# A graph, attention and slice network layer on one core: two stages become one unrolled stage

### What does this kernel compute?

```python
edge_index = jnp.stack([src, dst])
xn = _layernorm(x, axis=-1)
x = x + gnn(xn, edge_index, W1, b1, W2, b2) + mix(xn[None], wq, wk, wv, wo, ...)[0]
x = x + ffn(_layernorm(x, axis=-1)[None], ...)[0]

# gnn: deg counts the incoming edges and the loop
deg_inv_sqrt = jnp.where(deg > 0, jax.lax.rsqrt(deg), 0.0)
norm = deg_inv_sqrt[src] * deg_inv_sqrt[dst]
h = x @ W1
msgs = h[src] * norm[:, None]
out = jax.ops.segment_sum(msgs, dst, num_segments=num_nodes) + b
# mix: k and v are normalised per head, no softmax
kv = jnp.einsum('bhsd,bhse->bhde', layer_norm(k), layer_norm(v)) / S
ga = jnp.einsum('bhsd,bhde->bhse', q, kv)
```

### What does the change do?

The two stages become one, `prepare_and_project`, in which every engine steps through slots k = 0, 1, 2, ... written out in full. In slot k the statistics are those of tile k, the transpose that of tile k - 1, the key and value projection that of tile k - 2, the square sums those of tile k - 3, the normalisation and the head sums those of tile k - 4. The work of the old first stage is dealt out over the slots: the indirect loads of rows and edges to slots 2 to 6, the turning of edges to 9 to 12, the degrees to 11 to 14, the logit weights to 15 to 22.

- The normalisation of x moves from VectorE to ScalarE (a scale and a shift, the shift made on GpSimd).
- The two powers of a tile, one for its row and eight for its heads, become one power of nine columns, of which the heads belong to the tile three earlier.
- The features by W1 are kept in float32 in SBUF and scaled and split from slot 15 on, at most three tiles in a slot.
- An edge outside its group of five gets a place that no iota holds, so that no mask is made or multiplied; the key becomes target times 25 plus source tile. The coverage flag comes from the sum of the degrees.
- The copy of the third stage reads its PSUM result with a stride of 25 instead of runs of five.

```diff
-        for phase in (prepare, attention_stats, build_and_convolve, general,
+        for phase in (prepare_and_project, build_and_convolve, general,
...
+        early = [
+            ("kv", Wkv, t["wkvT"].rearrange("(k p) n -> p k n", p=128)),
+            ("first", first_i, t["firsts"].partition_broadcast(BL)),
+            ("W1", W1, t["W1"].rearrange("(k p) n -> p k n", p=128)),
+            ("b1c", b1c, t["b1"].rearrange("(p a) -> p a", a=1)),
+            ("b1", b1B, t["b1"].partition_broadcast(BL)),
+        ]
...
+        KV, TP, HB, SMALL, AC, BIG = [0, 1, 2], 3, 4, 5, 6, 7
+        ROW, TOP, DEG = 128, 256, 400
+        SPLIT_AT = 15
...
+        def projected(k):
+            return max(0, min(NB, k - 3 if k < 20 else k - 2 if k < 24 else k - 1))
...
+        def split(k):
+            return max(0, min(3 * (k + 1 - SPLIT_AT), projected(k - 1)))
...
+            def powers(k):
+                lo_, hi_ = (0 if k >= 3 else 2 * HEADS), (2 * HEADS + 1 if k < NB else 2 * HEADS)
+                if k < NB:
+                    pool.wait_ge(ve_r, k + 1)
+                if k >= 3:
+                    pool.wait_ge(ss_r, k - 2)
+                if k >= 4:
+                    pool.wait_ge(xn_r, min(NB, k - 3))
+                if k >= 7:
+                    pool.wait_ge(kv_r, k - 6)
+                pool.tensor_tensor(rw[:, k % 4, lo_:hi_], pw[:, k % 3, lo_:hi_],
+                                   s.half[0:BL, 0:1].to_broadcast([BL, hi_ - lo_]), ALU.pow).then_inc(pow_r, 1)
+            def shifts(i):
+                pool.wait_ge(pow_r, i + 1)
+                pool.tensor_scalar(shift[:, i % 4:i % 4 + 1], mv[:, i % 4, 0:1], rw[:, i % 4, 2 * HEADS:], -1.0,
+                                   ALU.mult, ALU.mult).then_inc(shift_r, 1)
...
+            for k in range(NB + 3):
+                if k < NB:
+                    variance(k)
+                powers(k)
+                if k < NB:
+                    shifts(k)
+                if k == 0:
+                    pool.iota(row0, pattern=[[1, BL], [0, 2]], base=0, channel_multiplier=0).then_inc(ident_r, 1)
+                    pool.memset(s.loT[:, :, WB:WP], -1.0).then_inc(spread, 1)
+                    pool.memset(s.keyT[:, :, WB:WP], -1.0).then_inc(spread, 1)
+                if k == 1:
+                    pool.wait_ge(norm_sb, 1)
+                    pool.tensor_tensor(norm, norm, s.plus[:, 0:1], ALU.pow).then_inc(norm_pow, 1)
+                if k == 2:
+                    pool.wait_ge(rows_at, 1)
+                    rows_of(0)
+                    rows_of(1)
+                    rows_of(2)
+                if k == 3:
+                    rows_of(3)
+                    rows_of(4)
+                if k == 4:
+                    pool.wait_ge(edges_at, 1)
+                    edges_of(0)
+                    edges_of(1)
+                if k == 5:
+                    edges_of(2)
+                    edges_of(3)
+                if k == 6:
+                    edges_of(4)
+                if k == 8:
+                    pool.wait_ge(got["temp"], 16)
+                    pool.tensor_scalar(temp, temp, 0.1, 5.0, ALU.max, ALU.min).then_inc(clipped, 1)
+                if k in (13, 14):
+                    pool.wait_ge(deg_sb, 1)
+                    cols = slice(0, 13) if k == 13 else slice(13, NB)
+                    pool.tensor_tensor(s.dinvN[:, cols], s.dinvN[:, cols],
+                                       s.half[0:BL, 0:1].to_broadcast([BL, cols.stop - cols.start]), ALU.pow).then_inc(dinv_r, 1)
...
+            def split_low(i):
+                dve.wait_ge(hi_r, i + 1)
+                dve.scalar_tensor_tensor(s.h1[:, i, HID:2 * HID], hraw[:, i, :], s.dinvN[:, i:i + 1], s.h1[:, i, 0:HID],
+                                         ALU.mult, ALU.subtract).then_inc(lo_r, 1)
...
-                dve.tensor_copy(src[:, cols], pair[:, :, 0]).then_inc(divided, 1)
-            link(dve.tensor_scalar(low_ok, loc, 0.0, None, ALU.is_ge))
-            link(dve.scalar_tensor_tensor(valid, loc, float(W), low_ok, ALU.is_lt, ALU.mult))
-            dve.tensor_reduce(vsum, valid, AX.X, ALU.add).then_inc(counted, 1)
-            dve.scalar_tensor_tensor(locm, loc, 1.0, valid, ALU.add, ALU.mult).then_inc(masked, 1)
-            link(dve.scalar_tensor_tensor(keym, hi, float(W), loc, ALU.mult, ALU.add))
-            dve.scalar_tensor_tensor(keym, keym, 1.0, valid, ALU.add, ALU.mult).then_inc(masked, 1)
-            for j in range(W):
-                dve.tensor_scalar(L[:, :, j], locT, float(j), None, ALU.is_equal).then_inc(hot, 1)
...
+                dve.tensor_scalar(loc[:, q * SLOTS:(q + 1) * SLOTS], pair[:, :, 1], t5[:, q:q + 1], float(W),
+                                  ALU.subtract, ALU.min).then_inc(loc_done, 1)
...
+            for k in range(NB + 5):
+                if k < NB:
+                    statistics(k)
+                    aggregate(k)
+                if k == 0:
+                    dve.wait_ge(thr, 1)
+                    link(dve.tensor_copy(t5, t5_i))
+                    dve.wait_ge(got["kv"], 16)
+                    kv3 = Wkv.rearrange("p k (h d) -> p (k h) d", d=HD)
+                    m3 = mean.rearrange("p k h -> p (k h)")
+                    link(dve.tensor_reduce(m3, kv3, AX.X, ALU.add))
+                    link(dve.tensor_scalar(m3, m3, -1.0 / HD, None, ALU.mult))
+                    dve.tensor_tensor(kv3, kv3, bc(m3, HD), ALU.add).then_inc(centred, 1)
+                if k == 1:
+                    dve.wait_ge(got["first"], 16)
+                    first_counts(range(3))
+                if k == 2:
+                    first_counts(range(3, NQ))
+                    link(dve.tensor_scalar(rowf, n1, 1.0, 0.0, ALU.subtract, ALU.max))
+                    dve.tensor_copy(row_i, rowf).then_inc(rows_at, 1)
+                if k == 4:
+                    dve.wait_ge(sc_row, 1)
+                    for j in range(KC):
+                        dve.tensor_tensor(W1[:, j, :], W1[:, j, :], bank(s, SMALL, 128, ROW, HID), ALU.mult).then_inc(W1_r, 1)
+                if k >= 3 and k - 3 < NB:
+                    square_sums(k - 3)
+                if k >= 4 and k - 4 < NB:
+                    normalise(k - 4)
+                for i in halves(k):
+                    split_low(i)
...
+                    dve.scalar_tensor_tensor(keym, loc, float(NB), hi, ALU.mult, ALU.add).then_inc(masked, 1)
+                if k in (10, 11):
+                    a, n = (0, 300) if k == 10 else (300, NW - 300)
+                    if k == 10:
+                        dve.wait_ge(loc_r, 2)
+                        dve.wait_ge(iota_r, 1)
+                    dve.tensor_tensor(L[:, a:a + n, :], bc(locT.unsqueeze(2)[:, a:a + n, 0], W),
+                                      s.iotaW[:, 0:W, 0].unsqueeze(1).to_broadcast([128, n, W]), ALU.is_equal).then_inc(hot, 1)
+                if k == 12:
...
+            def normal(i):
+                act.wait_ge(shift_r, i + 1)
+                if i >= 3:
+                    act.wait_ge(tp_r, i - 2)
+                act.activation(xn[:, i % 3, :], xin[:, i % U, :], ACT.Identity, bias=shift[:, i % 4:i % 4 + 1],
+                               scale=rw[:, i % 4, 2 * HEADS:]).then_inc(xn_r, 1)
...
+            def features(i):
+                act.wait_ge(hmm_r, i + 1)
+                act.activation(hraw[:, i, :], bank(s, HB, BL, 0, HID), ACT.Copy).then_inc(h_r, 1)
+            def split_high(i):
+                act.wait_ge(h_r, i + 1)
+                act.activation(s.h1[:, i, 0:HID], hraw[:, i, :], ACT.Copy, scale=s.dinvN[:, i:i + 1]).then_inc(hi_r, 1)
...
+            for k in range(NB + 4):
+                if 1 <= k <= NB:
+                    normal(k - 1)
+                if 2 <= k < NB + 2:
+                    squares(k - 2)
+                if 1 <= k <= NB:
+                    turned_over(k - 1)
+                for i in projects(k):
+                    features(i)
+                if k == SPLIT_AT:
+                    act.wait_ge(dinv_r, 2)
+                for i in halves(k):
+                    split_high(i)
+                if k == 1:
+                    act.wait_ge(got["ln"], 16)
...
+            for k in range(NB + 4):
+                if 2 <= k < NB + 2:
+                    if k == 2:
+                        pe.wait_ge(centred, 1)
+                    project_kv(k - 2)
+                if 1 <= k <= NB:
+                    turn(k - 1)
+                for i in projects(k):
+                    if i == 0:
+                        pe.wait_ge(W1_r, KC)
...
+                if k == 9:
+                    pe.wait_ge(xy_kept, 4)
+                    pe.wait_ge(kept, 1)
+                    pe.wait_ge(loc_done, NQ)
+                    turn_edges(loc, 0)
+                if k == 10:
+                    pe.wait_ge(loc_r, 2)
+                    pe.wait_ge(masked, 1)
+                    turn_edges(lo, BL)
+                if k == 11:
+                    pe.wait_ge(spread_e, 2)
...
```

(212 more changed lines are left out.)

466 lines of the change are left out of this document (186 added, 280 removed).

### What did one profiled run look like?

The page is one execution under the profiler, slowest core; times in us unless marked ns, Lnnn a source line. Parts: engine busy times, 40 slices in busy tenths (PEclk is TensorE's granted clock), DMA queues, the critical chain, the costliest instruction groups (busy, mean ns, idle before and its releaser), DMA issues. The chain is left out here.

```text
span 581.5 us, 12525 instructions
## 1 busy us (share of the span) xinstructions
PE 494.2 (85%) x4071; PEld 366.7 (63%) x4071; DVE 382.1 (66%) x764; ACT 227.3 (39%) x454; POOL 243.1 (42%) x306
## 2 busy tenths in 40 slices
PE   3662799998899999999679899999999886675896
PEld 1452466665699999999555556555655654344796
DVE  4384477776688788888002667888787899527332
ACT  1110234342487778777220224444444444411000
POOL 5502487776002112112102356666666676565000
PEclk9999999999599999999979989999999999886799
DMA  6200232220000000000001111311111100000132
GB/s 160 56 16 20 87 82 83 84 62 27 1 1 5 0 0 0 0 0 0 3 20 57 42 31 35 107 31 36 36 36 35 37 28 1 1 9 1 37 96 90
DMA packets 22218, 21.14 MB, mean 36 GB/s; under 512 B 3096, under 2 KB 21441, under 8 KB 22178
## 3 DMA queue, kind: packets, MB, share of 16 engines
q1 hardware_dynamic: 17968, 16.46, 10.1%
q10 hardware_dynamic: 3250, 3.20, 1.8%
q0 software_dynamic: 960, 0.96, 0.7%
HBM read 14.21 MB, written 6.40 MB: 35 GB/s over the span
## 5 line engine op out<-in xcount | busy, mean ns | idle before, releaser
L907 ACT ACTIVATE adj<-PS 125x500 f32 (+3 forms) x175 | 90.7, 565 | 27.6 <-PE PS L939 25.8
L950 PE MATMUL PS<-h_parts,adj 125*125 125x128 f16 x1250 | 94.2, 223 | 1.2 <-DVE yz L867 1.2
L950 PEld LDWEIGHTS PS<-h_parts,adj 125*125 (+1 forms) x1250 | 83.5, 137 | 2.5 <-issue 1.6
L1382 PE MATMUL PS<-adj,h_parts 125*128 125x500 f16 (+1 forms) x350 | 80.9, 355 | 0.0
L883 POOL TENSOR_TENSOR h_parts<-yz,h_parts 125x128 f32 (+1 forms) x25 | 21.4, 857 | 122.6 <-ACT h_parts L915 122.6
L939 PE MATMUL PS<-agg_rows 128*125 128x125 f16 x625 | 61.2, 232 | 1.5 <-issue 1.4
L860 DVE TENSOR_TENSOR agg_rows<-iotaW,loT 128x750 f16<-128x750 f16 x100 | 57.7, 577 | 5.2 <-PE PS L939 2.7
L860 DVE TENSOR_TENSOR agg_rows<-iotaW,keyT 128x750 f16<-128x750 f16 x100 | 57.7, 577 | 0.0
L1382 PEld LDWEIGHTS PS<-adj,h_parts 125*128 125x128 f16 x350 | 32.5, 97 | 32.0 <-issue 0.8
L939 PEld LDWEIGHTS PS<-agg_rows 128*125 128x125 f16 x625 | 49.3, 145 | 4.9 <-issue 2.6
L705 POOL TENSOR_TENSOR adj<-adj,minus_half 125x8 f32<-125x8 f32 x25 | 42.7, 1707 | 16.6 <-DVE adj L668 16.6
(11 more groups left out here) (225 smaller groups left out, 866.5 us busy)
## 6 DMA issues: line engine op xcount, KB each, us to landing
adj<-in_x SPq DMA_DIRECT2D x50, 125.0 KB
xnT_spill<-adj SPq DMA_DIRECT2D x25, 125.0 KB, 2.2
out<-adj ACTq DMA_DIRECT2D x25, 125.0 KB
keyT<-xnT_spill SPq DMA_DIRECT2D x9, 125.0 KB, 2.1
loT<-xnT_spill SPq DMA_DIRECT2D x8, 125.0 KB, 2.1
adj<-xnT_spill SPq DMA_DIRECT2D x8, 125.0 KB, 2.1
adj<-in_wkvT SPq DMA_DIRECT2D x1, 512.0 KB
adj<-in_WxT SPq DMA_DIRECT2D x1, 512.0 KB, 11.1
```

The source lines that it names most:

```text
L907: act.activation(dst, src, ACT.Copy).then_inc(copied, 1)
L950: pe.matmul(dst, s.adj[0:BL, bass.ds((t - 2) * N + h * BL, BL)], s.h1[:, h, p * HID:(p + 1) * HID], start=(h == 0 and p == 0), stop=False, ...
L1382: mm = pe.matmul(bank(s, CV[c % 2], 128, 0, n * BL), s.h2[:, h, p * HID:(p + 1) * HID], adj[:, c * CHUNK:c * CHUNK + n, h, :], start=(x == ...
```

### How long did it take before?

| | us |
|---|---|
| median of the timed runs | 580.79 |
| the profiled execution: its own time | 583.23 |
| its span | 581.5 |
| last instruction on a compute engine in the first stage ends | 52.7 |
| first instruction of the second stage on ScalarE or TensorE | 60.2 |
| first instruction of the third stage | 147.0 |

### Did it help?

The kernel now needs 3.3% less time.

The changed kernel takes 560.37 us (median of 4 runs, 559.86 to 562.77), the kernel before 580.32 us (577.27 to 585.87): a ratio of 0.967, with a 95% interval of 0.963 to 0.971. It is faster by 20.0 us.

A forecast was written before the change was run, and what follows sets the result against it. Dependent chains, then a loop-bound tile stage, ran in series to 147.0 us. Overlapped: slot 8 at 44, plus 61, drain 7, block change 3, about 115; 32 us less, minus 2 for bubbles: 581 - 30 = 551 us, range 538 to 565.

The forecast's parts named there:

- The main cause, overlap: Up to the third stage: the first stage's dependent chains hide behind the tiles; start about 115 us instead of 147.0.
- The bound of the old second stage: Old tile loop: bound by its loop, one tile following another at 3.23 us mid stage, 2.63 us near its end.
- The figure of 2.9 us: New stage: time a slot should need, with one row's power gone and no feature feedback through two engines.
- the old first stage's last 18 us: End of the old preparation: a chain of dependent steps, TensorE busy for 6.64 us and ScalarE for 1.52.
- The front: New stage before slot 8: edge loads share GpSimd with some six powers of 1.71 us; slot 8 at 44 us.
- slots 8 to 24 at 61 us: New stage's seventeen slots: 49 us at about 2.9 us each plus 12 us of added work, ending at 105 us.
- The prediction's 12: Slots 8 to 24: edge turning, degrees and logit weights add about 12 us in all.
- The end: After slot 24: the drain of four tiles takes 7 us and the block change 3 more.
- the 2 us that the prediction had set aside for bubbles: Around slots 4 to 12: 2 us taken off the gain because in-order engines wait for each other.
- the 117 us that it counted on: Third stage's start: about 115 us by the sum of slots, drain and block change, with 2 us allowed for bubbles.
- The later stages stay as they are: From the third stage on: no change, so the total is 581 - 30 = 551 us.
- The rival, strided reads of PSUM that cost 0.25 us a copy: Third stage's 175 copies, stride 25: 44 us more in all, 595 us; chance of slower by over 2%: 0.03.

### Why was the prediction right, and where its size was off?

The prediction was a gain of 30 us from hiding the preparation behind the tiles; the gain is 20.0 us, inside the range (538 to 565 us) but near its edge.

**The main cause, overlap, was named and is shown.** The third stage starts at 127.2 us in place of 147.0. Up to there the same 556 matmuls keep TensorE busy for 99.5 us in place of 105.7, and it is idle for 27.7 us in place of 41.3: 13.6 of the 19.8 us are idle time filled, 6.2 are matmuls that take less time. With the same instructions put in series, preparation first and tiles after, the kernel takes 594.0 us in place of 560.4. Up to the third stage it takes 162.5 us, of which the preparation is 70.6 and the tiles are 91.9; overlapped they take 127.2, and the two old stages took 147.0. The tiles by themselves, taken together, have not become cheaper: from the first one's statistics to the third stage they took 89.8 us in the kernel before. The three other parts of the change that were tried by themselves moved nothing: the loop of the kernel before written out in full took 579.3 us against 580.8 in the runs beside it, the masks put back 558.9 us against 560.4, the two powers made separate again 561.2. The normalisation on ScalarE, the features kept and split later, and the missing change of block were not tried alone; the kernel in series has all three and is slower than the kernel before.

**The bound of the old second stage was read half rightly.** The prediction took the spacing of 2.63 us near the end of the old loop as one that a tile could reach. But those last turns hold no transposes, which take 0.43 us a tile, so it was never the spacing of a whole tile. The 3.23 us that it read in mid stage is one of its widest gaps; most are 3.15. The figure of 2.9 us that it set between the two spacings came out well by luck: undisturbed tiles, in the kernel with the work in series, follow each other every 2.94 us, but not for the reasons given, the saved power above all, as two powers cost nothing measurable. In the old loop the weight loads of TensorE's transposes waited for the tile that VectorE normalises, by 0.2 us a time:

```profile
PEld PS L742 <- DVE adj L662: 3.2, 15, 0.2
```

The row gives the engine and line that waited and for whom, then us in total, times and the longest, from 70 to 135 us. In the new stage the transposes stand behind the next projection, and this wait is gone in undisturbed tiles. That it makes up the 0.21 us between the two spacings was not tried. Its reading of the old first stage's last 18 us, with TensorE busy for 6.64, took a stretch (40 to 58 us) that runs 5 us past that stage's last instruction; no term of its sum hangs on it.

**The front was nearly right.** Slot 8 was put at 44 us. Its key and value projection starts at 48.5 us, 4.5 us late. Up to there the changed kernel needs 38.4 us from tile 0 to tile 6, where the kernel with the work in series needs 21.2. Of these 17.2 us, 6.2 lie between the first two tiles (10.9 us against 4.7). The prediction had GpSimd's loads and powers in view there, but TensorE waits for ScalarE. The program has ScalarE wait for the load of the gains for keys and values before it normalises the second tile, whose shift was ready at 13.9 us. These are rows of the changed kernel's timeline:

```profile
16.82 0.35 ACT L702 ACTIVATE adj<-ident,adj 64x64 f32<-64x64 f32 x1 [6.85 <-DMA adj<-in_ln]
...
17.85 0.59 ACT L642 ACTIVATE adj<-adj 125x256 f32<-125x256 f32 x1
...
18.49 0.68 PE L758 MATMUL PS<-ident,adj 125*128 125x125 f32 x2 [4.69 <-ACT adj L642]
```

Another 10.0 us lie between tile 3 and tile 6 (18.8 against 8.8). There GpSimd issues five of its ten indirect loads, of 1.2 to 1.3 us each, between its powers, ScalarE waits for its shift, and TensorE waits behind ScalarE (1.5 and 2.2 us); the rest is the folding of weights, which TensorE does here too, and TensorE's pace, told below. How the 10.0 us divide between these was not tried.

**The step that failed: slots 8 to 24 at 61 us** (17 slots of 2.9 us, plus 12 us for edge turning, degrees and logit weights). Between the projections of tile 6 and of tile 23 the changed kernel takes 66.6 us. The same stretch of tiles with nothing of the preparation beside it takes 54.3 us in the series kernel, and the difference, 12.3 us, is the added work. The prediction's 12 met it, though it gave no working for it; TensorE's own matmuls for turning, degrees and logit weights are 9.7 us of it. What was mis-sized is the tiles' own part, 54.3 us in place of 49. The term left out is the late splitting of the features. The first eight gaps of the stretch are 2.94 us each; the nine behind them, from slot 16 on, come to 30.8 us, 4.3 more than at 2.94. From slot 15 on three tiles are split in a slot, which occupies ScalarE for 0.99 us and then VectorE for 0.93. VectorE waits for ScalarE's half, so its work for the tiles comes late, and TensorE waits for that. The timeline of the series kernel shows it in a gap of 3.69 us:

```profile
119.18 0.99 ACT L666 ACTIVATE h_parts<-adj,dinv_cols 125x128 f16<-125x128 f32 x3
...
119.62 0.93 DVE L509 SCALAR_TENSOR_TENSOR h_parts<-adj,dinv_cols,h_parts 125x128 f16<-125x128 f32 x3 [2.37 <-ACT h_parts L666]
...
121.62 0.68 DVE L504 TENSOR_TENSOR adj<-PS,adj 125x512 f32<-125x512 f32 x1
...
122.35 0.69 PE L786 MATMUL PS<-adj 125*65 125x65 f32 x8 [0.53 <-DVE adj L504]
...
122.88 1.93 PE L770 MATMUL PS<-adj 128*125 128x512 f32 x4
```

And as the projections by W1 lag behind and catch up, slots 20 and 24 hold a second one, of 0.70 us, which waits for ScalarE's copy of the first. There the next tile starts 4.07 us after its predecessor:

```profile
132.49 1.93 PE L770 MATMUL PS<-adj 128*125 128x512 f32 x4
...
135.55 0.70 PE L778 MATMUL PS<-adj 128*125 128x128 f32 x4 [0.37 <-ACT adj L662]
...
136.29 0.28 ACT L662 ACTIVATE adj<-PS 125x128 f32<-125x128 f32 x1 [0.79 <-PE PS L778]
...
136.56 1.93 PE L770 MATMUL PS<-adj 128*125 128x512 f32 x4
```

This attribution rests on these rows; no run left the late splitting out.

**The end took 12.1 us, not 10.** From the last but one tile's projection at 115.1 us to the third stage at 127.2 there is the drain and the change of block. The three misses, 4.5 + 5.6 + 2.1 us, less the 2 us that the prediction had set aside for bubbles, are the 10.2 us by which the third stage starts later than the 117 us that it counted on.

**"The later stages stay as they are" held for the work, not for the profiled time.** From the start of the third stage to the end the profiled executions take 434.5 us before and 430.9 after. The first 16 us of the third stage tell it. The kernel before, then the changed one:

```profile
146.97:163.00 16.03, 15.59 (x100) 12.81 (x101) 13.10 (x27) 9.40 (x21) 0.00 (x0) 0.62 0.00 1
```
```profile
127.19:143.00 15.81, 15.36 (x146) 13.11 (x147) 14.73 (x30) 11.44 (x25) 0.00 (x0) 0.81 0.01 2
```

The granted clock averages 0.62 there before and 0.81 after, with 100 and 146 matmuls done. TensorE had drained in both, and when it takes up work at its lower level, 1.2 GHz, how long that lasts differs between executions: 428.4 to 434.5 us for the later stages in the profiled executions of the six kernels. The kernel before with its loop written out, whose later stages are the same, took 428.7. So 3.6 us of the difference of the two spans (581.5 and 558.1 us) isn't of the change; the execution that was profiled before was 2.9 us above its kernel's median, too.

**The rival, strided reads of PSUM that cost 0.25 us a copy, didn't occur:** 566 ns a copy against 565.

### What carries over to other kernels?

When a stage of dependent small steps stands in front of a stage that is bound by one engine, dealing its steps out over the other's turns pays, but count both sides: take the work that it adds to the bound engine's turns at full length, and ask what the dealing out delays, here the features that had to be kept, copied and split later. Look too at what each engine waits for, in the order of its program, in its first turns: one load, waited for too early on ScalarE, kept TensorE waiting for 4.7 us. Read the pitch of a loop only from turns that hold all of its work; the last turns of a pipeline leave some out and look too fast. Of a change in several parts, most parts may be neutral: run each alone, and the same instructions in another order, before the credit is given.

### What did the runs show of the hardware?

**The pace of TensorE has to be read from its matmuls, as the granted clock in the records may say 1.00 beside a slower pace.** In the first 140 us of the kernel before the column stands at 1.00 throughout, yet its first key and value projection took 3.62 us and a later one 1.88, by its timeline and the stretch around the first:

```profile
62.00:66.00 4.00, 3.54 (x6) 1.81 (x7) 1.85 (x6) 0.38 (x1) 1.20 (x4) 1.00 0.40 103
```
```profile
62.93 3.62 PE L750 MATMUL PS<-adj 128*125 128x512 f32 x4
...
67.33 1.88 PE L750 MATMUL PS<-adj 128*125 128x512 f32 x4
```

Its matmuls of the logit weights took 419 ns each, against 275 in the changed kernel, and 7.1 us in all against 4.0. The groups by line, before and after:

```profile
L565 PE MATMUL PS<-adj 64*128 64x64 f32 x32 | 7.1, 419 | 0.0
```
```profile
L865 PE MATMUL PS<-adj 64*128 64x64 f32 x32 | 4.0, 275 | 0.0
```

The changed kernel does record the lower level in its first stage, by these rows by stretch:

```profile
14.00:18.00 4.00, 0.00 (x0) 0.00 (x0) 2.77 (x12) 1.18 (x7) 0.28 (x1) 0.88 0.64 132
18.00:22.00 4.00, 3.51 (x5) 1.07 (x6) 2.10 (x8) 1.90 (x4) 3.21 (x6) 0.50 0.83 173
...
38.00:41.00 3.00, 1.01 (x7) 0.89 (x8) 2.00 (x6) 1.56 (x4) 2.52 (x3) 0.98 0.10 36
41.00:47.00 6.00, 6.00 (x14) 2.28 (x14) 1.93 (x6) 1.78 (x5) 5.25 (x7) 0.50 0.32 89
```

At 18 and at 41 us, behind idle stretches of TensorE of 4.7 and 2.2 us (13.8 to 18.5 and 37.8 to 40.0), the granted clock is 0.50, the level of 1.2 GHz, and the key and value projection of a tile takes 3.38 and 3.72 us; each time TensorE is then busy without a pause and the clock returns to 1.00, 2.4 GHz, where the same projection takes 1.93. The Trainium skill, "TensorE: Matmul & The Clock Gate", Part 1, says that low speed is the default and that activity releases it, with 1.2 and 2.4 GHz as its two levels; the durations go with it, being in the ratio 1.8 to 1.9. So interleaving has a side effect: from 50 us on, the matmuls of the preparation run among those of the tiles at the faster pace. With the work in series those of the logit weights took 420 ns each again.

**A small GpSimd operation can take over four times its time beside one of VectorE.** The shift of a tile, one column, takes 0.26 us as a rule. In the timeline of the changed kernel, beside a VectorE operation on 1024 columns, it took 1.17, and the normalisation behind it waited:

```profile
107.40 1.28 DVE L628 SCALAR_TENSOR_TENSOR Wc<-adj,Wc 128x1024 f16<-128x1024 f32 x1
107.64 1.17 POOL L407 TENSOR_SCALAR adj<-adj 125x1 f32<-125x1 f32 x1
...
108.84 0.60 ACT L642 ACTIVATE adj<-adj 125x256 f32<-125x256 f32 x1 [1.74 <-POOL adj L407]
```

The Trainium skill, "SBUF — State Buffer", section "SBUF: two separate sides", has a pair of ports which the two engines share and which is held by one of them for a whole instruction, by VectorE also when it reads two inputs from SBUF and GpSimd reads SBUF. This operation reads two and GpSimd's reads SBUF, and the trace agrees: GpSimd's ended 0.13 us after VectorE's.

**A power on GpSimd costs mostly by columns.** It took 0.57 us for one column, 1.64 for eight and 1.82 for nine here, 2.43 for thirteen, and 4.36 for the 25 of the kernel before. Putting one column with eight therefore saves some 0.4 us of GpSimd in a tile, and with the two made separate again the kernel took 561.2 us against 560.4, so it buys nothing here.
